# Outputs of gated linear attention as quarter-array products in two banks, copied to SBUF by two engines

## The diff under test

The outputs of a chunk become 64x64x64 products on the four quarters of TensorE's array: 16 intra-chunk, in two groups of eight with other work between them, and 16 inter-chunk from chunk 1 on. They go into the first 256 columns of two PSUM banks, the same ones for every chunk. ScalarE copies one bank to SBUF (into the free half of `S_mid`) and VectorE the other; the square and the scaling read the copies. The zero halves of `vJ` and `S_mid` are no longer used, and GpSimd's state operands are half as wide.

```diff
+        heads = S_mid[:].rearrange("p n a (u v) -> p u (n a) v", u=2)[:, 1, :, :]
...
+        head_bank = pR[:, :, 0:4 * D]
...
-            def outputs(i, c):
+            def intra(c, p, h, g, r, start):
+                rows = slice(p * C, p * C + C)
+                head = 2 * g + r
+                return mm(head_bank[r * C:(r + 1) * C, h, (p * 2 + g) * D:(p * 2 + g + 1) * D],
+                          aT[rows, c % 2, h, head * C:(head + 1) * C], vJ[rows, c, h, 0:D],
+                          start=start, stop=(c == 0), skip_group_check=True)
+
+            def inter(c, p, h, g, r):
+                rows = slice(h * D, h * D + D)
+                return mm(head_bank[r * C:(r + 1) * C, h, (p * 2 + g) * D:(p * 2 + g + 1) * D],
+                          qT[rows, p, c, 2 * g + r, :], S_mid[rows, c, p, 0:D],
+                          start=False, stop=True, skip_group_check=True)
+
+            def first_outputs(i, c):
                 pe.wait_ge(a_ready, i * NC + c + 1)
-                if c >= 2:
-                    pe.wait_ge(on_ready, i * NC + c - 1)
+                if c > 0:
+                    pe.wait_ge(heads_ready, i * NC + c)
+                    pe.wait_ge(heads_ready_v, i * NC + c)
                 else:
                     pe.wait_ge(raw_ready, i * (NC - 1) + NC - 1)
+                settle(pe)
+                for g in range(2):
+                    for r in range(2):
+                        for p in range(2):
+                            last = intra(c, p, 1 - p, g, r, g == 0)
+                last.then_inc(first_psum, 1)
+
+            def more_outputs(i, c):
+                pe.wait_ge(first_psum, i * NC + c + 1)
                 if c > 0:
                     pe.wait_ge(mid_ready, i * (NC - 1) + c)
-                o = pO[c % 2][:].rearrange("t (p g) (h v) -> t g h p v", p=PAIRS, h=2)
-                for h in range(2):
-                    for g in range(2):
-                        last = mm(o[:, g, h, :, :], aT[:, c % 2, h, g * P:(g + 1) * P], vJ[:, c, h, :],
-                                  start=(h == 0 and g == 0), stop=(c == 0), skip_group_check=True)
-                for p in range(PAIRS):
-                    for g in range(2):
-                        if c > 0:
-                            last = mm(pO[c % 2][:, 2 * p + g, :],
-                                      qT[:, p, c, 2 * g:2 * g + 2, :].rearrange("p r c -> p (r c)"),
-                                      S_mid[:, c, p, :], start=False, stop=True, skip_group_check=True)
+                settle(pe)
+                for g in range(2):
+                    for r in range(2):
+                        for p in range(2):
+                            last = intra(c, p, p, g, r, False)
+                if c > 0:
+                    for p in range(PAIRS):
+                        for g in range(2):
+                            for r in range(2):
+                                for h in range(2):
+                                    last = inter(c, p, h, g, r)
                 last.then_inc(o_psum, 1)
...
                 for c in range(NC):
-                    outputs(i, c)
+                    first_outputs(i, c)
                     if c == 1:
                         project_queries(i, 1, range(3, 4))
-                    if more and c == 2:
-                        norm_transposes(i + 1, routed)
                     if c % 2 == 0 and c + 2 < NC:
                         scores(i, c + 2)
                     if c == 0:
                         project_queries(i, 1, range(2, 3))
                     if c in (3, 5, 7):
                         merge_heads(i, (c - 3) // 2, more)
+                    more_outputs(i, c)
+                    if more and c == 2:
+                        norm_transposes(i + 1, routed)
                     if c > 0:
                         out_transposes(i, c - 1)
...
             def squares(i, c):
                 act.wait_ge(o_psum, i * NC + c + 1)
-                a(sq[:, c % 2, :], pO[c % 2][:].rearrange("p k v -> p (k v)"), ACT.Square)\
+                if c >= 2:
+                    act.wait_ge(on_ready, i * NC + c - 1)
+                a(heads[:, c % 2 * 8:c % 2 * 8 + 4, :], head_bank[:, 0, :].rearrange("p (k d) -> p k d", d=D),
+                  ACT.Copy).then_inc(heads_ready, 1)
+                act.wait_ge(heads_ready, i * NC + c + 1)
+                act.wait_ge(heads_ready_v, i * NC + c + 1)
+                a(sq[:, c % 2, :].rearrange("p (n d) -> p n d", d=D), heads[:, c % 2 * 8:c % 2 * 8 + 8, :], ACT.Square)\
                     .then_inc(sq_ready, 1)
...
             def head_norm(i, c, last=False):
+                dve.wait_ge(o_psum, i * NC + c + 1)
+                v.tensor_copy(heads[:, c % 2 * 8 + 4:c % 2 * 8 + 8, :],
+                              head_bank[:, 1, :].rearrange("p (k d) -> p k d", d=D)).then_inc(heads_ready_v, 1)
                 dve.wait_ge(sq_ready, i * NC + c + 1)
...
                 v.tensor_tensor(
-                    on[:, c % 2, :, :].rearrange("p k (h d) -> p (k h) d", d=D),
-                    pO[c % 2][:].rearrange("p k (h d) -> p (k h) d", d=D),
-                    wide(rs[:, c % 2, :].unsqueeze(2), P, 8, D), ALU.mult).then_inc(on_ready, 1)
+                    on[:, c % 2, :, :].rearrange("p k (h d) -> p h k d", d=D),
+                    heads[:, c % 2 * 8:c % 2 * 8 + 8, :].rearrange("p (h k) d -> p h k d", h=2),
+                    wide(rs[:, c % 2, :].rearrange("p (h k) -> p h k", h=2).unsqueeze(3), P, 2, 4, D),
+                    ALU.mult).then_inc(on_ready, 1)
...
                 for c in range(NC - 1):
...
-                    g.tensor_tensor(S_mid[:, c + 1, :, :].rearrange("p a (h v) -> p a h v", h=2),
-                                    wide(S_raw[:, c, :, :].unsqueeze(2), P, PAIRS, 2, D),
-                                    wide(own_step[:, :, c, :].unsqueeze(3), P, PAIRS, 2, D), ALU.mult)\
+                    g.tensor_tensor(S_mid[:, c + 1, :, 0:D], S_raw[:, c, :, :],
+                                    wide(step[:, :, c].unsqueeze(2), P, PAIRS, D), ALU.mult)\
                         .then_inc(mid_ready, 1)
```

More of the change, by code:

```diff
@@ L306, in build @@
         sq_ready = sem("sq_ready")
+        heads_ready = sem("heads_ready")
+        first_psum = sem("first_psum")
+        heads_ready_v = sem("heads_ready_v")
         ss_ready = sem("ss_ready")
@@ L573, in state_updates @@
                             last = mm(pR[h * D:(h + 1) * D, p, c * D:(c + 1) * D], kJ[rows, c, h * D:(h + 1) * D],
-                                      vJ[rows, c, h, p * D:(p + 1) * D], start=True, stop=True)
+                                      vJ[rows, c, h, 0:D], start=True, stop=True)
                 last.then_inc(upd_psum, 1)
@@ L883, in values @@
                             goes = slice(p * C, p * C + C)
-                            a(tiles[goes, :, odd, :, p * D:p * D + D],
+                            a(tiles[goes, :, odd, :, 0:D],
                               pA[g][came, :, :].rearrange("p t (q h d) -> p t q h d", h=2, d=D)[:, :, p, :, :],
@@ L1525, in mids @@
                 settle(pool)
[L1526 to L1530, removed]
                 for c in range(NC - 1):
```

## The program it belongs to

```python
def step(S, inp):                       # q, k, v, g: [B, H, T, D], D = 64
    qt, kt, vt, gt = inp
    S = jnp.exp(gt)[..., None] * S + kt[..., None] * vt[..., None, :]
    o = jnp.einsum('bhk,bhkv->bhv', qt, S)
    return (S, o)
...
# o: RMS norm over D, weight g_norm_weight, @ Wo, layer norm, + x
# then router, top 2 of 8 experts, gelu/gated feed-forward, layer norm
```

## The kernel as it stood

| | before |
|---|---|
| time, median of 3 | 1212.91 us |
| the profiled execution, its own time | 1217.03 us |
| its span | 1215.0 us |
| TensorE's granted clock, mean | 0.981 |
| TensorE busy, of 300 to 700 us | 394.79 of 400 us |
| VectorE busy, of 300 to 700 us | 320.60 of 400 us |
| ScalarE busy, of 300 to 700 us | 244.49 of 400 us |
| GpSimd busy, of 300 to 700 us | 226.71 of 400 us |

### One profiled run, no edit

One profiled execution on the slowest core, in us unless ns is written; L12 is line 12 of the kernel. 1 busy time (PEld: TensorE's weight loads), 2 busy tenths in 40 slices (PEclk: granted clock), 3 DMA queues, 4 the chain that ended last, 5 costly groups with the idle time before them and its releaser, 6 DMA issues.

```text
span 1215.0 us, 29645 instructions
## 1 busy us (share of the span) xinstructions
PE 1155.1 (95%) x9166; PEld 987.2 (81%) x9166; DVE 771.2 (63%) x2380; ACT 652.0 (54%) x1653; POOL 554.6 (46%) x686
## 2 busy tenths in 40 slices
PE   8999999999999999999999999399999999999895
PEld 5888878878888888888888888299999999988762
DVE  5777887887887887787787878333333333333337
ACT  4656657557557547557557555144444444443336
POOL 2344564554664654654654743323333333332326
PEclk8999999999999999999999999599999999999998
DMA  7000110100101101100101103243111111111534
GB/s 284 10 28 13 32 44 9 35 28 24 35 18 32 37 18 30 39 18 28 42 15 28 35 14 116 70 126 100 50 46 51 46 51 48 48 48 40 182 123 185
DMA packets 59676, 67.50 MB, mean 56 GB/s; under 512 B 6896, under 2 KB 49664, under 8 KB 59264
## 3 DMA queue, kind: packets, MB, share of 16 engines
q1 hardware_dynamic: 48720, 41.10, 10.8%
q0 software_dynamic: 8448, 17.45, 4.4%
q10 hardware_dynamic: 2480, 8.61, 2.2%
HBM read 37.98 MB, written 29.15 MB: 55 GB/s over the span
## 4 chain that ended last, share of the span: by engine, by line
PE 73%; DVE 13%; ACT 5%; issue 4%; DMA 3%; POOL 0%; DVEq 0%; ACTq 0%; SPq 0%; POOLq 0%
PE pO L779 10%; PE pJ L561 7%; PE pO L606 6%; PE pW L639 5%; PE pO L611 5%; PE pA L770 5%; PE pA L771 4%; PE pJ L770 4%; PE pJ L771 4%; PE pA L590 4%; PE pT L622 3%; PE pA L561 3%; PE pJ L532 2%; PE pA L539 2%; PE pJ L519 2%
## 5 line engine op out<-in xcount | busy, mean ns | idle before, releaser
L1658 POOL DMA_INDIRECT expert_out<-y,tail x136 | 130.2, 957 | 263.3 <-ACT y L1040 239.8
L890 ACT ACTIVATE sq<-pO 128x512 f32<-128x512 f32 x128 | 76.0, 594 | 156.6 <-PE pO L606 105.4
L606 PEld LDWEIGHTS pO<-vJ,aT 128*128 128x128 f32 x1024 | 127.9, 192 | 21.4 <-issue 18.8
L1569 POOL DMA_INDIRECT expert_rows<-x1n,rowi x120 | 120.3, 1002 | 49.2 <-issue 28.2
L606 PE MATMUL pO<-vJ,aT 128*128 128x128 f32 x1024 | 139.0, 279 | 1.0 <-DVE aT L1176 0.9
L779 PE MATMUL pO<-wdown_sb,vJ 128*128 128x128 f32 x1088 | 134.1, 277 | 0.0
L779 PEld LDWEIGHTS pO<-wdown_sb,vJ 128*128 128x128 f32 x1088 | 128.4, 194 | 0.0
L1437 DVE TENSOR_TENSOR vJ<-pA,kJ 128x256 f32<-128x256 f32 x136 | 57.6, 425 | 108.5 <-ACT kJ L1029 108.5
L1183 DVE TENSOR_REDUCE ss<-sq 128x8 f32<-128x512 f32 x128 | 86.4, 675 | 62.0 <-ACT sq L890 61.2
L611 PE MATMUL pO<-S_mid,qT 128*128 128x128 f32 x896 | 118.3, 275 | 0.0
L611 PEld LDWEIGHTS pO<-S_mid,qT 128*128 128x128 f32 x896 | 109.1, 192 | 0.0
(11 more groups left out here) (234 smaller groups left out, 2427.7 us busy)
## 6 DMA issues: line engine op xcount, KB each, us to landing
xt<-expert_rows SPq DMA_DIRECT2D x69, 130.0 KB, 2.2
xa<-x SPq DMA_DIRECT2D x16, 256.0 KB, 3.0
xr<-x SPq DMA_DIRECT2D x16, 256.0 KB, 2.9
after_attention<-x SPq DMA_DIRECT2D x16, 256.0 KB, 2.4
arena<-after_attention ACTq DMA_DIRECT2D x8, 512.0 KB, 3.6
expert_rows<-zeros SPq DMA_DIRECT2D x8, 390.0 KB
expert_out<-y,tail POOLq DMA_INDIRECT x136, 2.2
wgate_sb<-wgate SPq DMA_DIRECT2D x1, 2048.0 KB, 10.4
```

What stands on the lines that cost most here:

```text
L606: last = mm(o[:, g, h, :, :], aT[:, c % 2, h, g * P:(g + 1) * P], vJ[:, c, h, :], start=(h == 0 and g == 0), stop=(c == 0), skip_group_che ...
L1569: g.indirect_dma_start(out=xs_dram, in_=x1n[:, k, t, :], in_offset=None, out_offset=bass.IndirectOffsetOnAxis(ap=rowi[:, k, t:t + 1], axis ...
L1658: g.indirect_dma_start(out=ys_dram, in_=y[:, k, :], in_offset=None, out_offset=bass.IndirectOffsetOnAxis(ap=tail[:, k, 1:2].bitcast(U32), ...
```

## Expected

TensorE was taken as the wall before, VectorE's longer in-order sequence as the limit after: 7.4 - 1.6 = 5.8 us a sequence, times 16 is 93 us, giving 1306 us, range 1265 to 1335.

## On the chip

New time over old: 1.198, so slower.

| | before | after |
|---|---|---|
| time, median | 1215.47 us (10 runs) | 1456.75 us (10 runs) |
| ratio | | 1.198, interval 1.1961 to 1.1999 |
| span of the profiled execution | 1215.0 us | 1455.5 us |
| TensorE's granted clock, mean | 0.981 | 0.909 |
| one sequence | 46.6 us | 61.5 us |

The kernel became 19.8% slower. Sixteen sequences of 14.9 us more are 238 of the 241 us. No engine is full any more: from 300 to 700 us both TensorE and VectorE lost busy time, so what the kernel lost are waits between engines.

The account below looks back on a forecast made before the run.

Parts of the forecast that it names:

- VectorE's sequence grows by the copy and the square, the saving of TensorE can't be used.: VectorE, each chunk: copy (about 0.4 us) and square (0.59 us) enter its in-order sequence; TensorE can't use its freed time.
- 0.93 us a chunk, 7.4 us a sequence, less 1.6 us of idle time that it fills.: VectorE's copy and square with neighbours' overlap, less idle filled ahead of chunk 3's and 4's reductions: 5.8 us a sequence.
- The keys of the next sequence wait for VectorE, so its lateness reaches TensorE.: Between sequences: the next keys start only after VectorE's normalised rows, so its lateness reaches TensorE; no separate size.
- TensorE frees about 1.2 us a chunk.: TensorE's output products: 32 small ones per chunk at 18.6 ns, an estimated 0.6 us where 1.78 us stand.
- The rival named for the other side: Square hides, copies (3 us a sequence) fit VectorE's idle time, some 2 us of TensorE's saving survive: about 1180 us; faster 0.07.

## Review

### Why the prediction was wrong

The prediction was 1306 us with a range of 1265 to 1335; the kernel took 1456.75 us. The direction was right, the size wrong.

- **The main cause.** The chunk's head norm, a circle of products, copy, square, reduction, scaling and transposition over three engines that work in order, became longer in two ways at once. The copies with the square behind them put about 1.2 us a chunk into VectorE's sequence: added alone to the kernel before, with the old products, they cost 140 us (1353.2 us). Moving the second half of a chunk's products behind the scores and the merge made VectorE wait for TensorE: that order alone, in the kernel before, cost 146 us (1359.7 us), and put back in the changed kernel it returned 110 us (1346.3 us). VectorE's copies and its waits in the norm grew by 236 us in all, of a span longer by 240.5. Of the 151 us by which the forecast fell short, 110 are the order's, with the fall of the clock that came with it; with the order put back the kernel is 133 us over the kernel before, where the forecast had 93. Taken one by one, copies and order come to 286 us, and together to 241, so they share a part.
- **"VectorE's sequence grows by the copy and the square, the saving of TensorE can't be used."** Right as a mechanism. The kernel with copies and old products took 1353.2 us, that with copies, new products and the old order 1346.3 us. Even these 7 us aren't shown to be the products', as the copies stood in line in the first and side by side in the second.
- **"0.93 us a chunk, 7.4 us a sequence, less 1.6 us of idle time that it fills."** Mis-sized. Copy start to reduction start is 1.15 to 1.26 us: the copy 0.39 to 0.43, the square 0.63 where 0.59 was assumed, and about 0.1 us for handing over from VectorE to ScalarE and back. I had taken off the overlap of neighbours, which here stood only between operations of one engine with no wait between them (0.69 us long, 0.61 us apart): an operation that another engine waited for counted with its whole length. And of the 1.6 us counted as filled only 0.6 were, since ahead of chunk 3's copy VectorE still waited 2.46 us, for 2.71 ahead of its reduction before. A sequence grew by 8.8 us by the copies alone (55.4 for 46.6), not by 5.8.
- **The step that failed: the sum has no term for the new order of TensorE's work.** The second group of a chunk's products had moved behind scores and merge, and the prediction put this at nothing, without a reason: it took TensorE to be held up only by VectorE's lateness. But the scores of chunks 4 and 5 wait for a query that VectorE makes after chunk 1's scaling, and each merge waits for a transposed copy of ScalarE. Whatever stands behind them in the queue waits too, and now those were the very products that VectorE needed next: 139.3 us of idle time ahead of the copies, of which 21.0 were left with the order put back.
- **"The keys of the next sequence wait for VectorE, so its lateness reaches TensorE."** It did reach TensorE, but not there. Ahead of the keys' projection TensorE waited 8.8 us before the change and nothing after it. It waited ahead of the scores (52.3 us for 0.3 before), of the merges (44.7 for 0.3), of the transposes (39.0 for 0.2) and of a chunk's first products (51.0 for 1.0).
- **"TensorE frees about 1.2 us a chunk."** Wrong by reading the row count as products. A float32 product shows as two rows, so the state update's 56 rows are 28 products; a chunk's 32 products measured 0.39 + 0.39 + 0.51 = 1.29 us at the full clock, where 1.78 stood before. That is 0.5 us, and where both groups stand together the second waits another 0.24 us for the first. The sum used none of it, so this error didn't move the forecast.
- **The clock was not in the sum.** With TensorE busy 320.08 of 400 us where it had been busy 394.79, its granted clock averaged 0.909 for 0.981, and three stretches of each sequence ran at 1.2 GHz: scores at 1.99 for 1.09 us, merges at 3.44 and 3.78 for 1.95. With filler products in the waits, the clock went back to 0.982 and the time to 1416.0 us, so it cost some 41 us of the 241. The Trainium skill, page "TensorE: Matmul & The Clock Gate", section "HAM oscillation — how this bites in real kernels", tells of TensorE falling to half clock by waiting between bursts; the trace agrees, with waits of 0.48 to 2.77 us here. These 41 us can't be added to the order's 110: the slow scores and merges stood exactly where VectorE waited for them, and with the order put back the clock rose to 0.952.
- **The rival named for the other side** (the square hides behind other work, 1180 us) is refuted: VectorE waited 98.2 us for the square after the change, 0.76 us in nearly every chunk, and with the square read from PSUM the kernel took 1402.8 us.

What stays open: what the loss of the two alternating banks costs by itself, and what the filler products' own stalls are. TensorE waits for the single pair, as the rows of its first group of products show, before and after:

```profile
L606 PE MATMUL pO<-vJ,aT 128*128 128x128 f32 x1024 | 139.0, 279 | 1.0 <-DVE aT L1176 0.9
```

```profile
L603 PE MATMUL pO<-vJ,aT 64*64 64x64 f32 x4096 | 129.1, 246 | 51.0 <-DVE S_mid L1219 43.9
```

How much of these 43.9 us reaches the kernel's time isn't shown. The kernel that had only the copies kept its alternating banks and still took 1353.2 us, so the banks aren't needed to explain a loss of that size. All kernels with the new products have a single pair, and a second pair wasn't tried, as the other banks are in use and halves of one bank can't serve: by the Trainium skill, page "PSUM — Partial Sum Buffer", section "PSUM bank collisions raise a hardware error", a product may not be written to a bank while another engine reads other columns of it; no run here shows that. With order and square both repaired the kernel took 1264.1 us, 51 us over the kernel before, and its copies keep VectorE busy for 52.5 us: that leaves little room for the banks, but it wasn't measured.

### What to carry to other kernels

Before moving an instruction later in the queue of an in-order engine, list what each instruction that it now stands behind waits for: here scores and merges that wait for VectorE and ScalarE cost 110 us in the changed kernel and 146 us in the kernel before, once the products that feed VectorE came after them. A copy out of PSUM that another engine waits for adds its full length, the other engine's work and both handovers, 1.2 us here, to the engine that copies; let the consumer read PSUM itself (here 54 us in the changed kernel, 82 us with the order put back). When an engine's waits shift, compare busy and idle time of one engine group by group: four terms located the added time within 8 us in six of seven kernels. Then take each suspect out or put it alone into the old kernel, as the ledger doesn't name the cause.

### What the runs showed of the hardware

- TensorE's granted clock fell to 0.50 (1.2 GHz) behind short waits between bursts of products: in one sequence after waits of 0.48 and 2.77 us, of 1.77 us, and of 1.52 and 0.88 us; with the old products in the new order, to 0.52 after a wait of 2.24 us. Filler products of 128x256 in bf16, 48 in a sequence, held it at 1.00 from 300 to 700 us.
- Products of 64x64x64 in float32 that go round the four quarters cost 37 ns each in the state update (28 in 1.04 us) and 32 to 49 in the groups of a chunk's outputs (16 in 0.51, 8 in 0.39 us), those of 128x128x128 222 ns (4, shown as 8 rows, in 0.89 us). Eight full products of a chunk, half of whose operands were zeros, thus became 32 small ones, and 1.78 us became 1.29 us.
- Splitting a chunk's products into two groups, where the second waits until the first has finished, cost 0.17 to 0.28 us of TensorE's time in a chunk when both stand together (idle ahead of the second group with the order put back, 30.3 us in 128 chunks).
- A copy of 128x256 from PSUM took 384 ns on ScalarE and 415 on VectorE; squaring 128x512 took 594 ns from PSUM and 630 ns from SBUF, the same in the changed kernel's layout as from one contiguous buffer, so the copies didn't speed up what read them.
